# Grouped variances in two layer normalizations, and a residual that a scan's output transfers add up

**Profiler page.** How to read it: one execution, slowest core, us unless ns; L and a number is a source line. 1 busy time by engine, 2 the same in 40 slices (tenths; PEclk the granted TensorE clock), 3 DMA queues, 4 the chain that set the end, 5 groups by cost and what they waited for, 6 DMA issues and landing times. The chain is left out here.

```text
span 5107.3 us, 111249 instructions
## 1 busy us (share of the span) xinstructions
PE 4393.9 (86%) x41797; PEld 3086.1 (60%) x41980; DVE 2820.4 (55%) x4166; ACT 2335.4 (46%) x5018; POOL 983.5 (19%) x902
## 2 busy tenths in 40 slices
PE   7999967888866699999999996415999999999979
PEld 6777732222225477777777774213878787878865
DVE  2111056665421588888888885422655555555634
ACT  1111013554553477777777774402545444444520
POOL 2110012102000344444444441010000000000000
PEclk9999967998986799999999997657989899888979
DMA  1000011111123100000000003777333333233368
GB/s 51 29 33 16 10 43 50 38 38 50 50 84 125 30 26 28 28 26 27 28 28 28 28 24 148 268 112 217 78 82 82 82 75 89 73 87 76 87 142 234
DMA packets 350732, 364.06 MB, mean 71 GB/s; under 512 B 162160, under 2 KB 297456, under 8 KB 336432
## 3 DMA queue, kind: packets, MB, share of 16 engines
q1 hardware_dynamic: 290896, 236.78, 17.0%
q0 software_dynamic: 12480, 55.32, 4.4%
q10 hardware_dynamic: 47040, 67.12, 3.6%
HBM read 214.85 MB, written 139.98 MB: 69 GB/s over the span
## 5 line engine op out<-in xcount | busy, mean ns | idle before, releaser
L2159 DVE COPY cv_gm<-cv_pf 128x512 f32<-128x512 f32 x1024 | 664.6, 686 | 418.3 <-PE cv_pf L2079 417.6
L2195 ACT ACTIVATE cv_gm<-cv_pf 128x512 f32<-128x512 f32 x1024 | 562.9, 597 | 505.6 <-PE cv_pf L2079 504.7
L2079 PE MATMUL cv_pf<-cv_ph,st_mt 64*128 64x128 f32 x8192 | 620.1, 295 | 41.9 <-issue 41.7
L2079 PEld LDWEIGHTS cv_pf<-cv_ph,st_mt 64*128 64x128 f32 x8192 | 547.0, 204 | 158.2 <-issue 91.6
L2100 PE MATMUL cv_py<-cv_gm,cv_ux 128*32 128x128 f32 x16384 | 610.8, 292 | 12.3 <-issue 10.8
L1465 DVE SCALAR_TENSOR_TENSOR mm_acc<-mm_raw,mm_cw,mm_acc 128x512 f32<-128x512 f32 x576 | 488.2, 890 | 76.3 <-ACT mm_acc L1366 71.5
L2100 PEld LDWEIGHTS cv_py<-cv_gm,cv_ux 128*32 128x32 f32 x16384 | 451.8, 116 | 65.0 <-issue 21.0
L714 ACT ACTIVATE att_e<-att_sc 128x512 f32<-128x512 f32 (+1 forms) x576 | 303.9, 559 | 331.7 <-PE att_sc L601 176.2
L794 DVE TENSOR_REDUCE att_mp<-att_pu 128x1 f32<-128x512 f32 (+2 forms) x576 | 344.5, 640 | 166.4 <-PE att_pu L688 78.6
L2040 POOL DMA_DIRECT2D y_prod<-cv_yp x64 | 56.7, 887 | 1459.8 <-DVE cv_yp L2167 1459.8
L688 PE MATMUL att_pu<-att_ks,att_qs 128*128 128x512 bf16 (+3 forms) x541 | 222.7, 422 | 69.4 <-DVE att_mp L794 57.8
(11 more groups left out here) (263 smaller groups left out, 7971.0 us busy)
## 6 DMA issues: line engine op xcount, KB each, us to landing
y_prod<-cv_yp POOLq DMA_DIRECT2D x64, 512.0 KB, 4.0
cv_yr<-y_prod SPq DMA_DIRECT2D x256, 128.0 KB, 3.2
ln_x<-t SPq DMA_DIRECT2D x16, 1024.0 KB, 4.8
hn<-ln_y ACTq DMA_DIRECT2D x16, 1024.0 KB, 4.6
mm_xin<-hn SPq DMA_DIRECT2D x64, 256.0 KB, 3.1
u<-dft_uo SPq DMA_DIRECT2D x16, 1024.0 KB, 4.6
cv_u<-u SPq DMA_DIRECT2D x128, 128.0 KB, 3.0
z_hat<-cv_zo SPq DMA_DIRECT2D x64, 256.0 KB, 3.6
```

What stands on the lines that cost most here:

```text
L2079: mm = pe.matmul(pf[:, n % 2, r, x * P:(x + 1) * P], mt[rows, par, half, 4 * n + x, :], ph[rows, k, par * P:(par + 1) * P], start=True, st ...
L2159: copy(gm[:, unit % 2, :, e0:e0 + 4], pf[:, n % 2, side].rearrange("p (x n) -> p n x", x=4)).then_inc(ready, 1)
L2195: evicting(act, lambda dst, src: act.activation(dst, src, ACT.Copy), 0)
```

**Old kernel.**

| what | us |
|---|---|
| kernel, median of 3 runs | 5098.51 (5088.9 to 5137.69) |
| the profiled execution, its time and its span | 5110.01, 5107.3 |
| mean granted clock of TensorE, share of full | 0.895 |
| busy over the span: TensorE, VectorE, ScalarE, GpSimd | 4393.9, 2820.4, 2335.4, 983.5 |
| first normalization: first load issued, last store issued | 1470.3, 1586.7 |
| scan: first and last of the 64 evictions of a result start | 1762.5, 3129.5 |
| second normalization: first load issued, last store issued | 3135.4, 3272.6 |
| one product of 128x128 by 128x512 in float32 at full clock, of 4 in 3.60 | 0.90 |

**Reference program.**

```python
def _ln_t(v, eps=1e-5):
    m = jnp.mean(v, axis=-1, keepdims=True)
    s = jnp.var(v, axis=-1, keepdims=True)
    return (v - m) / jnp.sqrt(s + eps)

x = _L0_conv_ref(x, ...)                       # (4, 64, 64, 128)
t = _to_tokens(x)                              # (4, 4096, 128)
t = t + _L1_attn_ref(_ln_t(t), ...)            # h_f + h_b: the scan forward and backward
t = t + _L1_ffn_ref(_ln_t(t), ...)
x = _from_tokens(t, x)
```

**Modification.** The normalization keeps all 32 tiles on the chip and works in place, in one software pipeline without loops. The variance product of tile n uses a weight matrix with one column of 1/128 at position n % 8 and zeros elsewhere, and eight tiles accumulate in one bank, so row i of that bank holds the variances of tile i of the group. One Ln and one Exp run for each eight tiles, and a third product per tile, with a matrix whose row i is ones, spreads the row to all partitions. The two scan directions' results are no longer stored to arrays of their own: GpSimd issues transfers that add them to the residual in DRAM, each after the one before has landed. The second normalization has one input and no second store. In the diff below, lines taken out of the normalization are marked by "...", since they are shown above.

```diff
...
+def layer_norm(nc, sems, name, g, src, out):
     s = Scope(nc, sems, name)
...
+    GROUP, QUAD, RING = 8, 4, 6
+    VAR_LAG, OUT_LAG = 4, 2 * GROUP
     with s.stack:
         mean_w = s.sb("mean_w", [P, P])
+        var_w = s.sb("var_w", [P, GROUP, P])
+        pick_w = s.sb("pick_w", [P, GROUP, P])
         eps = s.sb("eps", [P, 1])
...
+        x = s.sb("x", [P, TILES, BANK])
+        sq = s.sb("sq", [P, RING, BANK])
+        rs = s.sb("rs", [P, 2, BANK])
+        mean = s.ps("mean", [P, 3, BANK])
+        spread = s.ps("spread", [P, 3, BANK])
+        var = s.ps("var", [P, 2, BANK])
+        loaded = [s.sem(f"loaded{q}") for q in range(TILES // QUAD)]
+        w_in, mean_done, centred, squared, var_done, logged, rooted, spread_done, scaled, stored, eps_set = (
+            s.sem(n) for n in ("w_in", "mean_done", "centred", "squared", "var_done", "logged", "rooted", "spread_done",
+                               "scaled", "stored", "eps_set"))
+        src_v, out_v = (a.rearrange("p (t n) -> p t n", n=BANK) for a in (src, out))
         with nc.Block() as block:
             @block.sync
             def _(sp):
...
+                sp.dma_start(x[:, 0:QUAD], src_v[:, 0:QUAD]).then_inc(loaded[0], 16)
+                sp.dma_start(mean_w[:], g["c_mean"]).then_inc(w_in, 16)
+                sp.dma_start(var_w[:], g["c_var"]).then_inc(w_in, 16)
+                sp.dma_start(pick_w[:], g["c_spread"]).then_inc(w_in, 16)
+                for q in range(1, TILES // QUAD):
+                    sp.dma_start(x[:, q * QUAD:(q + 1) * QUAD], src_v[:, q * QUAD:(q + 1) * QUAD]
+                                 ).then_inc(loaded[q], 16)
+                for q in range(TILES // QUAD):
+                    sp.wait_ge(scaled, (q + 1) * QUAD)
+                    sp.dma_start(out_v[:, q * QUAD:(q + 1) * QUAD], x[:, q * QUAD:(q + 1) * QUAD]).then_inc(stored, 16)
+                sp.wait_ge(stored, 16 * (TILES // QUAD))
+            @block.tensor
+            def _(pe):
+                pe.wait_ge(w_in, 48)
+                for t in range(TILES + OUT_LAG):
+                    if t < TILES:
+                        pe.wait_ge(loaded[t // QUAD], 16)
+                        if t >= 3:
+                            pe.wait_ge(centred, t - 2)
+                        pe.matmul(mean[:, t % 3], mean_w[:], x[:, t], start=True, stop=True).then_inc(mean_done, 1)
+                    n = t - VAR_LAG
+                    if 0 <= n < TILES:
+                        pe.wait_ge(squared, n + 1)
+                        if n % GROUP == 0 and n >= 2 * GROUP:
+                            pe.wait_ge(logged, n // GROUP - 1)
+                        pe.matmul(var[:, n // GROUP % 2], var_w[:, n % GROUP], sq[:, n % RING], start=(n % GROUP == 0),
+                                  stop=(n % GROUP == GROUP - 1)).then_inc(var_done, 1)
+                    n = t - OUT_LAG
+                    if n >= 0:
+                        pe.wait_ge(rooted, n // GROUP + 1)
+                        if n >= 3:
+                            pe.wait_ge(scaled, n - 2)
+                        pe.matmul(spread[:, n % 3], pick_w[:, n % GROUP], rs[:, n // GROUP % 2], start=True, stop=True
+                                  ).then_inc(spread_done, 1)
             @block.vector
             def _(v):
                 v.memset(eps[:], 1e-5).then_inc(eps_set, 1)
...
+                for t in range(TILES + OUT_LAG):
+                    if t < TILES:
+                        v.wait_ge(mean_done, t + 1)
+                        v.tensor_tensor(x[:, t], x[:, t], mean[:, t % 3], ALU.subtract).then_inc(centred, 1)
+                    n = t - OUT_LAG
+                    if n >= 0:
+                        v.wait_ge(spread_done, n + 1)
+                        v.wait_ge(squared, n + 1)
+                        v.tensor_tensor(x[:, n], x[:, n], spread[:, n % 3], ALU.mult).then_inc(scaled, 1)
             @block.scalar
             def _(act):
...
                 act.wait_ge(eps_set, 1)
...
+                for t in range(TILES + GROUP):
+                    if t < TILES:
+                        act.wait_ge(centred, t + 1)
+                        if t >= RING:
+                            act.wait_ge(var_done, t - RING + 1)
+                        act.activation(sq[:, t % RING], x[:, t], ACT.Square).then_inc(squared, 1)
+                    n = t - VAR_LAG
+                    if n >= 0 and n % GROUP == GROUP - 1 and n < TILES:
+                        k = n // GROUP
+                        act.wait_ge(var_done, n + 1)
+                        if k >= 2:
+                            act.wait_ge(spread_done, (k - 1) * GROUP)
+                        act.activation(rs[:, k % 2], var[:, k % 2], ACT.Ln, bias=eps[:, 0:1]).then_inc(logged, 1)
+                        act.wait_ge(logged, k + 1)
+                        act.activation(rs[:, k % 2], rs[:, k % 2], ACT.Exp, scale=-0.5).then_inc(rooted, 1)
...
                              ).then_inc(row_low, 1)
 
 
-def mamba_scan(nc, sems, g, hn, st, outs):
+def mamba_scan(nc, sems, g, hn, st, total):
 
     s = Scope(nc, sems, "mm")
     XB = 3
     H2 = B // 2
     PER = dict(xin=16, rin=32, xc=2, halo=1, proj=3, evac=6, zmm=2, thz=2, zs=2, lmm=2, lexp=16, taps=9, th=3, silu=4,
                gmm=1, w=4, xtmm=2, btmm=1, bt=1, xd=2, xdd=2, yomm=2, ydmm=2, y=2, yadd=2, gate=2, stmm=2, stmp=1,
-               st=2, sq=4, rs1=1, rs=1, yn=4, ytmm=2, yta=2, omm=1, ob=1, stored=16)
-    FROM = dict(scalar="evac thz lexp th bt sq yn yta ob stored", vector="taps zs silu w xd y yadd st",
-                tensor="proj zmm lmm gmm xtmm btmm yomm ydmm stmm ytmm omm", gpsimd="xc halo xdd gate stmp rs1 rs",
+               st=2, sq=4, rs1=1, rs=1, yn=4, ytmm=2, yta=2, omm=1, ob=1, taken=1)
+    FROM = dict(scalar="evac thz lexp th bt sq yn yta ob", vector="taps zs silu w xd y yadd st",
+                tensor="proj zmm lmm gmm xtmm btmm yomm ydmm stmm ytmm omm", gpsimd="xc halo xdd gate stmp rs1 rs taken",
                 sync="xin rin")
     with s.stack:
...
                 t[n] = s.ps(f"{n}{d}", [P, BANK])
             t["sig"] = {n: Signal(s.sem(f"{n}{d}"), per) for n, per in PER.items()}
             D.append(t)
-        w_in, ready, passed_sp, passed_pool, passed_pe = (
-            s.sem(n) for n in ("w_in", "ready", "passed_sp", "passed_pool", "passed_pe"))
+        w_in, ready, passed_sp, passed_pool, passed_pe, landed = (
+            s.sem(n) for n in ("w_in", "ready", "passed_sp", "passed_pool", "passed_pe", "landed"))
         hv = hn.rearrange("p (b c n) -> p b c n", b=B, n=CH)
-        ov = [o.rearrange("p (b c n) -> p b c n", b=B, n=CH) for o in outs]
+        tv = total.rearrange("p (b c n) -> p b c n", b=B, n=CH)
         DMAS = 3 + 2 * 6
         WEIGHTS = 4 + 2 * 9
...
                     S["rs1"].now(pool, it, 1)
                     pool.tensor_tensor(t["rs"][:], t["rs"][:], nhalf[:], ALU.pow).then_inc(S["rs"].sem, 1)
 
-                def half(front, back, coming):
+                def add_total(it, d, t, S, first):
+
+                    S["ob"].now(pool, it, 1)
+                    if not first:
+                        pool.wait_ge(landed, it * 32 + 16 * d)
+                        pool.sem_inc(D[1 - d]["sig"]["taken"].sem, 1)
+                    hold(pool, passed_pool)
+                    pool.dma_start(tv[:, :, chunk(it, d), :], t["ob"][:], accum_op=ALU.add).then_inc(landed, 16)
+
+                def half(front, back, coming, last, first=False):
                     if coming:
                         run(copy_in, coming)
                     if back:
                         run(decayed_state, back)
+                    if last:
+                        run(add_total, last, first)
+                    if back:
                         run(gates, back)
                     if front:
                         run(halo, front)
...
                         run(into_state, front, 0)
                         run(into_state, front, 1)
 
-                halves(pool, half)
+                half(None, None, (0, 0), None)
+                half((0, 0), None, (0, 1), None)
+                half((0, 1), (0, 0), (1, 0), None)
+                half((1, 0), (0, 1), (1, 1), (0, 0), True)
+                with pool.Fori(0, NCH - 3) as it:
+                    half((it + 1, 1), (it + 1, 0), (it + 2, 0), (it, 1))
+                    half((it + 2, 0), (it + 1, 1), (it + 2, 1), (it + 1, 0))
+                half((NCH - 2, 1), (NCH - 2, 0), (NCH - 1, 0), (NCH - 3, 1))
+                half((NCH - 1, 0), (NCH - 2, 1), (NCH - 1, 1), (NCH - 2, 0))
+                half((NCH - 1, 1), (NCH - 1, 0), None, (NCH - 2, 1))
+                half(None, (NCH - 1, 1), None, (NCH - 1, 0))
+                run(add_total, (NCH - 1, 1), False)
+                pool.wait_ge(landed, 32 * NCH)
 
             @block.tensor
...
 
                 def result(it, d, t, S):
                     S["omm"].now(act, it, 1)
-                    S["stored"].before(act, it, 16)
```

(40 more changed lines are left out.)

**Outcome.** New time over old: 0.9873, so faster.

| | before | after |
|---|---|---|
| kernel, median (lowest to highest), 4 runs each | 5106.7 us (5088.9 to 5137.7) | 5046.3 us (5026.1 to 5066.8) |
| ratio, with its 95% interval | | 0.9873 (0.9836 to 0.991) |
| the profiled execution, its time and its span | 5110.0, 5107.3 | 5066.8, 5065.2 |

The kernel is 1.3% faster, 60 us between the medians. The times of these two kernels spread by 49 and 41 us, so the stages of the traces tell more than the totals. Each stage here runs from the first transfer or eviction named to the next one named. All are read from the starts of the same instructions in both traces. The second normalization's first load before the change starts at 3135.0 us; 3135.4 in the table ahead of the prediction is the load of its second input.

The account below looks back on a forecast made before the run. The prediction took hand-offs, not one engine, to bound the two normalizations. Savings of 14 and 35 us there plus 19 in the scan sum to 68 us, so 5098.5 becomes 5030 us, range 4975 to 5090.

Parts of the forecast that it names:

- The gain of the normalizations: Both normalizations: about 107 us each after the change, saving 14 us in the first and 35 in the second.
- TensorE becomes the bound: New normalizations: 96 products in an unbroken stream take 86 us at full clock, of 107 us for each stage.
- The scan's term: Scan: ScalarE loses its result store, 0.35 us from each of 64 halves, 22 us, less 3 for the last accumulation.
- The feared loss: Scan: accumulating 512-byte transfers occupy GpSimd or land late, delaying each half by 2 us: 128 us lost, 5178 us total.
- hand-offs in the old normalization: Both old normalizations: bound by hand-offs, not one engine; the first takes about 121 us with the landing, the second 142.

**Why the prediction held in its sum, and where two of its terms missed.**

The forecast was 5030 us, 68 less than before. The measured median is 5046.3 us, 60 less than that of before in the same series, and the ratio of 0.9873 is 65 us. The sum came out; the terms did not. The normalizations gave 18 us more than was forecast, and the scan with what follows it 20 less; that these two errors cancelled was luck.

**The gain of the normalizations was undersized: 14 and 35 us forecast, 22.7 and 44.0 measured.** The step reckoned 107 us for each new one, as 10 for the first load and constants, 86 for 96 products at the full clock, 6 for slow products at the start, 5 for the end. It was 99.0 and 97.9. In the first, the first product came 7.7 us after the first load was issued. From there to the end of the products it was 86 us, since products follow each other every 0.86 us, not 0.90, and the first products at the lower clock cost some 3.5 of it (85.85 against 96 x 0.858 = 82.4). The end took 5.5. That TensorE becomes the bound was right: with the third product of each tile left out, TensorE's stretch fell from 85.85 to 57.9 us and the two stages by 21 us each, to 78.4 and 76.9.

**The scan's term was wrong: 22 us forecast, 1.4 measured.** The step saw TensorE wait 17.6 + 7.7 us in 32 halves for two evictions on ScalarE, and ScalarE stand 0.9 us in each half behind its own store of the result. It took 0.35 us off each of 64 halves for the store, with nothing that showed the store in TensorE's way. Those two evictions stand ahead of the result's eviction and the store in ScalarE's program, so in the same half it could not delay them. After the change both waits are the same, 17.5 and 7.7 us. Behind the store stand the third tile's eviction, one more copy and the next half's tanh, and the tanh waits for VectorE's taps in any case. ScalarE got there earlier and waited longer, 114.8 us instead of 79.6 in 700 us of the scan, so nothing of the store's time reached the next half either. With the scan's output transfers left out altogether the scan still took 1367.0 us.

**The feared loss did not come.** An issue of the accumulating transfer took GpSimd 1.3 us, in a hole that was 7.4 us at its longest and 5.0 after, and it landed in 4.5 us where the plain stores took 2.6. Only the last one shows, between the scan's last eviction and the second normalization's first load: 7.6 us, against 5.5 before and 2.4 with the transfers left out. The forecast had 3 us for it; against before it is 2.1.

**The main cause is another than the change's name says.** Most of the forecast (49 of 68 us) rested on hand-offs in the old normalization, without telling which. The runs name them. With the residual summed by transfers alone, and the normalizations as before, the second fell from 141.9 to 119.8 us: about 22 us are two inputs and a second store saved. With that and the store's issue moved from ScalarE to SyncE, each normalization fell by a further 27 us, to 92.7 and 92.6. The changed kernel moved the store's issue to SyncE too, and reached 99.0 and 97.9. So what cost the other 45 us in the two old normalizations is that ScalarE waited, in its own program order, for VectorE's scalings so as to issue a store before it squared the next tiles; taking out that wait alone gives them back and more. All that was restructured beside that move gave nothing on top. Grouped variances with one Ln and Exp were worth 1.6 us in each stage (100.6 and 99.6 us without them), and the whole pipeline is 5 to 6 us slower than the old loop with the store moved. In the first normalization 2.7 us of that lie at the start, where the first product waits for three constants (7.7 us after the first load, against 5.0); the other 3.6 lie between the first product and the next stage's first load (91.3 and 87.7 us). What is not shown is whether the new pipeline needs the move: with its store issued by ScalarE it was not run, and its longer lags might have hidden the wait by themselves.

The Trainium skill, page "DMA: Bandwidth & Descriptors", section "Anatomy of one DMA — SWDGE (gpsimd) path", says that a transfer's wait on a semaphore happens on the issuing sequencer. The timeline agrees: between its last Exp and the next squares ScalarE stood still for 3.29 and 2.97 us, and of the 2.97 us 2.5 lay ahead of the store's issue. The same page's section "Issuing engines are not separate DMA queues" says that issuing from several engines saves only the sequencer's time to initiate, usually little. In this kernel the issue itself took 0.34 us, and moving eight of them saved 27 us, since the wait moved with it; the measurement decides.

**The totals scatter by more than the terms that missed.** The convolution's identical 24332 matmul records took 1250.0 to 1302.9 us in the traces of seven kernels, at mean granted clocks of 0.91 and 0.87. The changed kernel's trace was the longest, and with the same normalizations and no result transfer it was the shortest; the four other kernels that keep the adding transfers took 1252.5 to 1273.0. The profiled execution was also the slowest of the changed kernel's four, 5066.8 us against 5026.1 to 5048.8. So the 25.5 us lost there go with the granted clock of that one execution, and nothing ties them to the change; what sets the clock of a run stays open.

**What to carry to other kernels.**

Look at where each engine issues its stores. A store's wait for another engine stalls everything behind it in the issuing engine's order, and the cure is to move the issue to an engine that has nothing else to do, before anything is regrouped. Before a wait of engine A on engine B is counted as gain, follow B's program from the work to be removed to the awaited instruction. If B waits for something else on that way, as for the taps here, removing the work only lengthens that wait. Where totals scatter by 1%, compare stages between the same two instructions.

**What the runs showed of the hardware.**

- TensorE's granted clock was lower where its gaps were longer. In the old normalization with one input, with gaps of 4.4 to 4.8 us in each group of four tiles, the mean granted clock was 0.81 of 2.4 GHz and 128 matmul records took 72.0 us. With the store's issue moved to SyncE and the gaps about 2 us it was 0.91 and 62.4 us; without gaps 1.00 in the middle of the stage. In this pair of kernels a shorter wait on another engine went with products that were 9.6 us shorter. Gaps are not all: the convolution's same code got 0.87 to 0.92.
- A transfer that adds 256 KB to DRAM in pieces of 512 bytes took 1.28 us to issue on GpSimd and 4.5 us to land, where ScalarE's plain store of the same shape took 0.55 and 2.6 us.
- Each switch between Ln and Exp cost ScalarE the 1.28 us of its table load and no visible more: the load starts at the end of the function before it (1531.73 + 2.18 to 1533.92 us). The Trainium skill, page "ScalarE: Activation LUTs", section "What ACT_TABLE_LOAD costs", adds 1.38 us for draining to the 1.283 us of the load; the timeline shows the 1.28 and no gap of that size ahead of it.
